# The fill of the experts' rows issued after the last dot products' loads, and 24 idle products ahead of the first transposes

### What does this kernel compute?

```
x = x + fast_weights(layernorm(x))      # first stage, where the change acts
x = x + cross_attention(layernorm(x), context)
x = x + experts(layernorm(x))           # expert_in has 8 * 256 slots

# fast weights, per step t
v_old = einsum('bhij,bhj->bhi', W, k_t)
W = W + (beta_t * (v_t - v_old))[..., None] * k_t[..., None, :]
out_t = einsum('bhij,bhj->bhi', W, q_t)

# experts
expert_in = zeros((E, C, D)); expert_in = expert_in.at[expert_idx, pos].add(x_flat * keep)
```

### Which lines change?

The five fill transfers move in SyncE's list from behind the load of `wo` to behind the last load of `dots`. Their wait for `hT_ready` is dropped. TensorE runs 24 products of the identity with itself before its first transposes; their result is overwritten later.

```diff
             sp.dma_start(wo[:], w_o.rearrange("(c p) n -> p c n", p=P)).then_inc(wo_in, 16)
-            sp.wait_ge(id_ready, 3)
-            sp.wait_ge(hT_ready, TILES // 2)
-            slots = xe.rearrange("(p r) d -> p r d", p=P)
-            for c in range(0, GATE, P):
-                sp.dma_start(slots[:, :, c:c + P], ident[:].unsqueeze(1).to_broadcast([P, E * CAP // P, P])) \
-                    .then_inc(filled, 16)
-            sp.dma_start(slots[:, :, GATE:ROW], nobody[:].unsqueeze(1).to_broadcast([P, E * CAP // P, ROW - GATE])) \
-                .then_inc(filled, 16)
...
                     sp.dma_start(dots[:, n].rearrange("p t k h n -> p (t k h n)"),
                                  dots_d[hg, s].rearrange("(b t) k n -> b (t k n)", t=T)).then_inc(dots_in[s], 16)
+            sp.wait_ge(id_ready, 3)
+            slots = xe.rearrange("(p r) d -> p r d", p=P)
+            for c in range(0, GATE, P):
+                sp.dma_start(slots[:, :, c:c + P], ident[:].unsqueeze(1).to_broadcast([P, E * CAP // P, P])) \
+                    .then_inc(filled, 16)
+            sp.dma_start(slots[:, :, GATE:ROW], nobody[:].unsqueeze(1).to_broadcast([P, E * CAP // P, ROW - GATE])) \
+                .then_inc(filled, 16)
             for n, (hg, s) in enumerate(SOLVES):
                 sp.wait_ge(w_ready, n + 1)
                 sp.dma_start(wts_d[hg, s].rearrange("(b j) n -> b (j n)", j=T),
...
             pe.wait_ge(id_ready, 2)
+            for _ in range(24):
+                pe.matmul(pp[:, 0, 0, 0:P], ident[:], ident[:], start=True, stop=True)
             for j in range(4):
                 transpose_h(j)
```

### What did one profiled run look like?

One profiled execution on the slowest core, in us unless ns is written; L12 is line 12 of the kernel. 1 busy time (PEld: TensorE's weight loads), 2 busy tenths in 40 slices (PEclk: granted clock), 3 DMA queues, 4 the chain that ended last, 5 costly groups with the idle time before them and its releaser, 6 DMA issues. The chain is left out here.

```text
span 1323.3 us, 22939 instructions
## 1 busy us (share of the span) xinstructions
PE 1277.5 (97%) x8470; PEld 1073.1 (81%) x8470; DVE 1037.7 (78%) x1656; ACT 898.1 (68%) x1322; POOL 913.9 (69%) x652
## 2 busy tenths in 40 slices
PE   5899999999999999999999999999999999888998
PEld 4688888888887778888888888888888888777997
DVE  6355498859316889999999999999999999985554
ACT  5555433425646787878878888778788778675774
POOL 2544410225410799999999999999999989763553
PEclk9999999999999999999999999999999999997999
DMA  6702032146764989888888889888888888786671
GB/s 220 105 6 75 3 104 81 57 130 248 209 224 143 240 203 234 213 210 221 213 216 215 205 210 230 206 207 227 207 214 211 212 205 210 176 253 250 203 242 60
DMA packets 172379, 241.37 MB, mean 182 GB/s; under 512 B 34179, under 2 KB 78085, under 8 KB 172272
## 3 DMA queue, kind: packets, MB, share of 16 engines
q1 hardware_dynamic: 155040, 208.11, 62.5%
q10 hardware_dynamic: 15184, 25.96, 5.6%
q0 software_dynamic: 2048, 5.90, 1.1%
HBM read 64.79 MB, written 41.32 MB: 80 GB/s over the span
## 5 line engine op out<-in xcount | busy, mean ns | idle before, releaser
L1244 POOL TENSOR_TENSOR xa_pT<-xa_moved,xa_pT 128x1024 fp32r<-128x1024 f32 x246 | 588.0, 2419 | 14.2 <-ACT xa_pT L1782 14.0
L1594 PE MATMUL xa_S<-xa_kT,xa_qT 128*128 128x512 f32 x1536 | 379.4, 395 | 2.5 <-ACT xa_probs L1788 2.5
L1613 PE MATMUL xa_O<-xa_pT,xa_v 128*128 128x512 f32 x1536 | 376.7, 394 | 3.3 <-DVE xa_pT L1419 2.6
L1788 ACT ACTIVATE xa_probs<-xa_S,xa_mx_nb_rinv 128x1024 f32<-128x1024 f32 x256 | 286.1, 1118 | 137.3 <-DVE xa_mx_nb_rinv L1366 137.3
L1613 PEld LDWEIGHTS xa_O<-xa_pT,xa_v 128*128 128x128 f32 x1536 | 289.0, 189 | 69.9 <-POOL xa_pT L1244 3.5
L1594 PEld LDWEIGHTS xa_S<-xa_kT,xa_qT 128*128 128x128 f32 x1536 | 284.8, 188 | 66.9 <-ACT xa_probs L1788 4.6
L1363 DVE TENSOR_REDUCE xa_mx_nb_rinv<-xa_S 128x1 f32<-128x1024 f32 x256 | 302.7, 1209 | 45.7 <-PE xa_S L1594 45.7
L1376 DVE STREAM_TRANSPOSE xa_tq<-xa_probs 128x1024 f32<-128x1024 f32 x256 | 316.8, 1238 | 15.7 <-ACT xa_probs L1788 8.2
L1782 ACT ACTIVATE xa_pT<-xa_moved 128x1024 fp32r<-128x1024 f32 x254 | 253.9, 1050 | 4.1 <-DMA heads_q<-ci_outs 2.4
L506 PE MATMUL fw_pp<-fw_hT,fw_wqk 128*128 128x512 f32 x384 | 94.8, 404 | 4.4 <-DVE fw_hT L647 4.4
L506 PEld LDWEIGHTS fw_pp<-fw_hT,fw_wqk 128*128 128x128 f32 x384 | 73.1, 194 | 20.8 <-DVE fw_hT L647 3.0
(11 more groups left out here) (255 smaller groups left out, 1782.7 us busy)
## 6 DMA issues: line engine op xcount, KB each, us to landing
xa_moved<-xa_tq SPq DMA_DIRECT2D x508, 256.0 KB, 4.6
heads_k<-ci_outs SPq DMA_DIRECT2D x32, 256.0 KB, 2.1
heads_v<-ci_outs SPq DMA_DIRECT2D x32, 256.0 KB, 2.3
heads_q<-ci_outs SPq DMA_DIRECT2D x32, 256.0 KB, 2.2
xa_rawv<-heads_v ACTq DMA_DIRECT2D x32, 256.0 KB, 4.3
ex_w1s<-in_L_ffn_w_dram SPq DMA_DIRECT2D x8, 1024.0 KB, 7.0
ex_w2s<-in_L_ffn_w_dram SPq DMA_DIRECT2D x8, 1024.0 KB, 9.3
xa_rawq<-heads_q ACTq DMA_DIRECT2D x31, 256.0 KB, 4.3
```

The lines of the kernel that those rows point to most:

```text
L1244: pool.tensor_tensor(quadrants(pT[LO], r), unit_moved(r), quadrants(pT[HI], r).bitcast(F32), ALU.subtract).then_inc(lo_ready, 1)
L1594: last = pe.matmul(banks[:, k % 2], qT[a][:, i // GT % 2, q], kT[b][h % 2][:, k * 512:(k + 1) * 512], start=(n == 0), stop=(n == 2))
L1613: last = pe.matmul(O[:], v[a][:, j * P:(j + 1) * P], pT[b][:, r % PRING, k], start=(j == 0 and n == 0), stop=(j == JT - 1 and n == 2))
L1788: act.activation(probs[:, unit % RING], S[:, score_banks(unit)].rearrange("p a b -> p (a b)"), ACT.Exp, bias=nb[:, s % 2:s % 2 + 1], scale ...
```

### How fast was the old version?

| | |
|---|---|
| median of 3 executions | 1323.55 us (1322.42 to 1326.36) |
| the profiled execution: time, span | 1325.07 us, 1323.3 us |
| TensorE busy | 1277.5 us, 97% of the span |
| VectorE, ScalarE, GpSimd busy | 1037.7, 898.1, 913.9 us |
| mean granted clock of TensorE | 0.991 |
| SyncE's issue of the fill (five transfers) | 27.82 to 47.33 us |
| TensorE busy, 50 to 200 us | all of it |

### Did it help?

The kernel now needs 0.53% more time.

The changed kernel took 1331.07 us (median of 5, 1329.83 to 1334.7) against 1323.55 us before (median of 5, 1322.42 to 1326.54). The ratio is 1.0053, 95% interval 1.0033 to 1.0073: slower by half a per cent, where 0.3% faster was forecast, and outside the range.

A forecast was written before the change was run, and what follows sets the result against it. The prediction took TensorE to bound this stage, busy from 50 to 200 us. Its terms -5.1, -0.4 and +1.5 us summed to -4.0 us, giving 1319.5 us, range 1316.0 to 1324.0.

The forecast's parts named there:

- The gain from taking the fill away from the gram units: In a gram unit under the old fill: TensorE's 3.4 us stop and 1.7 us lost at half clock both go, -5.1 us.
- The idle products: At the cold start: 24 products keep TensorE busy from about 1.6 to 7 us before the first transposes, -0.4 us.
- The cost of the late fill: At the first combining: first solution reaches wtok near 195.5 instead of 178 us, VectorE's spreads then lag TensorE, +1.5 us.
- No new stop under v: During the projections of v: few instructions a microsecond, so no new starvation of TensorE under the moved fill; no time added.
- The strongest way to slower: Before the combining: fill drains later, solutions reach wtok 8 us later than figured, TensorE waits it all, 1327.5 us; slower 0.08.
- the slack: Before the combining: TensorE wants the first spread at 197 us, GpSimd has it at 197.5; margin called almost eaten.

### Why was the prediction wrong?

The main cause of the slowdown: the moved fill stood ahead of the store of the first solution in SyncE's list. The solution was ready at 173.3 us and its store was issued at 191.6 us; its values were back in `wtok` at 203.1 us, and TensorE stood idle for 10.47 us. VectorE and GpSimd spread these values into operands, which TensorE combines with v ahead of the output projection. With ScalarE issuing those transfers, and the fill exactly where it was, the kernel took 1321.73 us, ratio 0.9973. With the fill behind the second of those loads it took 1320.17 us, ratio 0.9959. With the fill moved and the idle products left out it took 1332.47 us, ratio 1.0050, as much as the whole change loses.

- **The gain from taking the fill away from the gram units, where TensorE computes 128 small products of q and k at a time (-5.1 us), held.** Without the idle products the last projections of v began at 156.69 us against 161.48, 4.8 us earlier; with them 5.07 us earlier. No stop and no half clock followed in the stretch the fill had left. The prediction read the old stop as instructions that came late under the full DMA engines. The traces bear this out, though no run varied it alone: the stop of 3.40 us in the kernel before, one of 0.43 us with only the idle products added, and one of 0.78 us with the fill behind the second load stand a multiple of 256 instructions apart in TensorE's program, and each ended 2.6 to 2.7 us after a 16 KB transfer of instructions began.
- **The idle products (-0.4 us) were mis-costed, and the term came near by luck.** They were taken as 24 of 0.23 us, ending at 7 us, with 3.5 us of idleness behind them. They ran as 48 instructions until 9.8 us, with 0.87 us of idleness, so the clock held for the first 24 projections: these took 5.73 us against 7.40. Then TensorE paused 2.93 us, its clock fell, and the next 24 projections took 7.32 us against 5.73. The lead at the first gram unit was 0.12 us. Alone, with the fill in its old place, the idle products made the kernel 0.36% faster (1320.78 us against 1326.08). There the projections after the pause ran at full clock, and the stop under the fill was 0.43 us instead of 3.40: most of that gain is the one that the move was to bring, so the two gains do not add.
- **The cost of the late fill (+1.5 us) is the step that failed; it was 12.6 us.** TensorE was 5.07 us ahead of the kernel before when the last projections of v began, and 7.57 us behind when the first output projection began. The mechanism was named and two sizes in it were wrong. First, `wtok` came 7.6 us later than figured. The prediction let SyncE be held 19.5 us, as by the old fill, and the store issued at 187 us; the issue took 23.7 us (16.83 and 6.85) and the store went out at 191.56. It let the store land at 193 us; the load that waits for it went out at 200.04. It had `wtok` at 195.5 us; it was 203.1. Second, the spreads were slower. The prediction took 1.16 us for each of VectorE's spreads and 2.05 us for each of GpSimd's. With both engines spreading at once VectorE's first three took 7.01 us instead of 3.49, and GpSimd's took 2.94 us each: 3.5 us more, on the engine that sets the pace. The 1.5 us of the forecast, these 7.6 and these 3.5 make the 12.6.
- **The half clock after the wait was left out of the sum, and cost nothing of its own.** After 10.47 us of idleness the clock was 0.50, and the first 80 products of the combining took 7.33 us against 4.59. But VectorE's spreads were the limit: the first output projection began 21.34 us after the first spread. With ScalarE issuing the transfers the clock was 1.00 through the combining, the first spread began at 193.34 us, and the output projection began 21.35 us after it.
- **No new stop under v: right.** TensorE ran v without a gap at a DMA share of 1.23.
- **The strongest way to slower was this very mechanism**, with solutions 8 us later than figured (they were 7.6 us later), and 1327.5 us, given a chance of 0.08. The 3.5 us of slower spreads bring that to 1331.0, and 1331.07 was measured. It deserved far more than 0.08: the slack was computed as half a microsecond, and each duration in the chain behind it came out longer, none shorter.

The Trainium skill, "DMA: Bandwidth & Descriptors", section "Rules for kernel authors", says that spreading transfers over issuing engines adds no bandwidth and only saves the sequencer's issue time. The runs agree: giving the solution's transfers to ScalarE saved the 18.2 us before the issue, while the store and load themselves took 9.7 and 10.4 us instead of 2.0 and 2.9. The same page, section "Queues, rings and completion order", says that a DMA engine takes turns between the queues that have work, packet by packet. That fits the store on ScalarE's queue landing at about 183 us, well before the fill was even fully issued (191.4 us).

### What carries over to other kernels?

Before a bulk transfer is moved, look at what stands behind it in the same issuing engine's list: a small transfer there is delayed by the whole issue of the bulk one (18.2 us here) and then by the drain of what was issued (8.5 us for a store that took 2.0). Put the bulk transfer behind the last short round trip that someone waits for, as the run with the fill behind the second load did, or issue the short ones from another engine and still allow several times their usual flight (9.7 and 10.4 us here instead of 2.0 and 2.9). And where slack comes out at a fraction of a microsecond from a chain of five durations, price the wait in full, and then ask which engine sets the pace once it ends: here it was VectorE, whose spreads had been made ahead of time before and were now made while TensorE needed them, the first of them at half their speed.

### What did the runs show of the hardware?

- The same fill took SyncE 19.5 us to issue in the kernel before, when the DMA engines were idle at its start, 23.7 us behind two loads of `dots`, and 21.6 us (15.14 and 6.49) behind a load of `wtok`. The store right behind it took 5.47 us to issue against 0.32.
- A pause of TensorE of 2.8 to 2.93 us before the second 24 projections had either outcome: full clock after it in the kernel before, with the idle products alone and with the move alone (5.73 to 5.75 us for 24 projections), half clock in the changed kernel, with the fill behind the second load and with ScalarE issuing the transfers (7.32, 8.36 and 7.36 us).
- The granted clock was recorded as 1.00 from the first instruction on, although the first 16 transposes and the first 24 projections of the kernel before were slow (3.65 us against 1.91, 7.40 against 5.73). The duration of the products is the safer sign at the start of a kernel.
- Idle products on 128x128 identity values in 4-byte floats ran as two instructions each, 0.34 us a product on average, where a transpose of the same size took one instruction.
- VectorE and GpSimd slow each other when both spread: 2.3 us instead of 1.16 and 2.94 us instead of 2.05 for the same operation. VectorE's first three spreads took 7.01 us at a DMA share of 0.79 and 7.02 us at one of 1.29, so the load of the DMA engines made no difference.
- TensorE's three stops without a semaphore stand 256 and 20 times 256 instructions from the first of them, each while the fill was in flight, and each ended 2.6 to 2.7 us after a 16 KB transfer of instructions began. Adding 96 instructions ahead of the first transposes moved the stop and changed it from 3.40 to 0.43 us. Under v, where TensorE ran about 9 instructions a microsecond, there was no stop at a DMA share of 1.23.
